# Gathers of table rows, with a wait for all of them after every sixth

**Trace summary.** The page is one execution under the profiler, slowest core; times in us unless marked ns, Lnnn a source line. Parts: engine busy times, 40 slices in busy tenths (PEclk is TensorE's granted clock), DMA queues, the critical chain, the costliest instruction groups (busy, mean ns, idle before and its releaser), DMA issues.

```text
span 386.0 us, 5551 instructions
## 1 busy us (share of the span) xinstructions
PE 381.6 (99%) x1797; PEld 326.6 (85%) x1798; DVE 334.1 (87%) x358; ACT 258.0 (67%) x450; POOL 283.6 (73%) x309
## 2 busy tenths in 40 slices
PE   8999999999999999999999999999999999999997
PEld 5888888888888888888888888888888886767764
DVE  7979999989789796997969979698799999698853
ACT  6999967677366673865757656776568679661353
POOL 5777777777777777777777777777777777777770
PEclk9999999999999999999999999999999999999999
DMA  7541134221511116111152111511124111011100
GB/s 223 138 148 30 29 87 138 29 28 15 199 28 29 28 14 201 26 28 29 14 200 28 28 28 27 190 26 27 28 49 169 19 15 14 13 17 14 16 13 4
DMA packets 17125, 23.03 MB, mean 60 GB/s; under 512 B 6245, under 2 KB 16183, under 8 KB 16186
## 3 DMA queue, kind: packets, MB, share of 16 engines
q1 hardware_dynamic: 7560, 17.62, 14.0%
q0 software_dynamic: 9536, 5.05, 10.3%
HBM read 22.61 MB, written 0.04 MB: 59 GB/s over the span
## 4 chain that ended last, share of the span: by engine, by line
PE 95%; ACT 2%; DMA 1%; DVE 1%; issue 1%; SPq 0%; DVEq 0%; ACTq 0%
PE cand L899 45%; PE cand L902 44%; PE bank_b L946 1%; PE cand L946 1%; PE bank_b L921 1%; DMA stage<-tabs 1%; PE bank_b L956 1%; PE bank_b L962 1%; PE cand L956 1%; ACT gates L726 1%; ACT high L693 0%; PE bank_b L1085 0%; PE bank_a L921 0%; ACT h L778 0%; PE cand L962 0%
## 5 line engine op out<-in xcount | busy, mean ns | idle before, releaser
L373 POOL DMA_INDIRECT rows<-table,row_idx x293 | 277.7, 948 | 91.2 <-issue 68.0
L899 PE MATMUL cand<-high,gates 128*128 128x462 f32 x826 | 310.1, 375 | 0.3 <-DVE gates L467 0.3
L902 PE MATMUL cand<-low,gates 128*128 128x462 f32 x826 | 307.9, 373 | 0.0
L899 PEld LDWEIGHTS cand<-high,gates 128*128 128x128 f32 x826 | 155.8, 189 | 25.1 <-issue 6.9
L902 PEld LDWEIGHTS cand<-low,gates 128*128 128x128 f32 x826 | 155.4, 188 | 18.6 <-issue 0.7
L500 DVE TENSOR_REDUCE picks<-masked 128x66 f32<-128x924 f32 x56 | 107.6, 1921 | 1.9
L492 DVE TENSOR_TENSOR masked<-cand,mask 128x924 f32<-128x924 f32 x58 | 64.8, 1118 | 29.3 <-PE cand L902 28.4
L726 ACT ACTIVATE gates<-distance,one 128x512 fp32r<-128x512 bf16 (+1 forms) x128 | 83.4, 703 | 0.0
L718 ACT ACTIVATE distance<-codes,minus_key 128x512 bf16<-128x512 f16 (+1 forms) x119 | 77.8, 704 | 0.1
L706 ACT COPY bank_b<-high 128x462 f32<-128x462 f32 x47 | 25.8, 549 | 52.9 <-DVE low L479 51.9
L467 DVE TENSOR_SCALAR gates<-bank_a,key_of 128x512 fp32r<-128x512 f32 (+1 forms) x82 | 56.0, 736 | 0.0
(11 more groups left out here) (114 smaller groups left out, 113.9 us busy)
## 6 DMA issues: line engine op xcount, KB each, us to landing
stage<-tabs SPq DMA_DIRECT2D x7, 1617.0 KB, 7.0
rows<-table,row_idx POOLq DMA_INDIRECT x293, 2.4
codes<-codes_dram SPq DMA_DIRECT2D x27, 128.0 KB, 3.0
stage<-tabs SPq DMA_DIRECT2D x7, 231.0 KB, 4.2
idx_raw<-sparse SPq DMA_DIRECT2D x1, 208.0 KB, 5.8
w_sb<-w2t SPq DMA_DIRECT2D x1, 128.0 KB
dense_sb<-dense_cols SPq DMA_DIRECT2D x1, 120.0 KB
x_and_y<-dense_rows SPq DMA_DIRECT2D x1, 112.0 KB
```

The source lines that it names most:

```text
L373: pool.indirect_dma_start(out=to, out_offset=None, in_=table[:, :], in_offset=bass.IndirectOffsetOnAxis(ap=row_idx[:, at:at + 1], axis=0), ...
L899: first = nc.tensor.matmul(to, gate, high[f % 2][:, k, :], start=(k == 0), stop=False)
L902: last = nc.tensor.matmul(to, gate, low[f % 2][:, k, :], start=False, stop=(k == CHUNKS - 1))
```

**Timings so far.**

- time, median of 3 runs: 387.82 us (387.79 to 387.82)
- the profiled execution: 387.78 us, its span 386.0 us
- TensorE matmul, busy: 381.6 us (99%)
- VectorE, busy: 334.1 us (87%)
- GpSimd, busy: 283.6 us (73%)
- ScalarE, busy: 258.0 us (67%)
- granted TensorE clock: 1.0 of full speed
- DMA, mean: 60 GB/s

**Task.**

```python
sp_emb = emb_tables[fidx, sp_input]                 # 2048 x 26 x 32
lin_vals = lin_tables[fidx, sp_input, 0]
lin_output = ds_input @ lin_w.T + lin_b + jnp.sum(lin_vals, axis=1, keepdims=True)
s = jnp.sum(sp_emb, axis=1)
bi_pooled = 0.5 * (s * s - jnp.sum(sp_emb * sp_emb, axis=1))
x = jnp.concatenate([bi_pooled, ds_input], axis=1)
h = jax.nn.relu(x @ w1.T + b1)                      # 256
h = jax.nn.relu(h @ w2.T + b2)                      # 128
out = jax.nn.sigmoid(h @ fw.T + fb + lin_output)
```

**Modification.** In GpSimd's loop, ahead of gather n (counted over all tiles) a wait is added where n is a multiple of six, but not among the last five gathers after the first of them. It waits until gather n - 1, and with it all that were issued into the same buffer's semaphore, has landed: `landed_at` gives the ring slot of gather n - 1 and the value that its semaphore then has. The gathers themselves, their order and their buffers stay as they are.

```diff
+    def landed_at(n):
+        t = max(u for u in range(TILES) if sum(GF[:u]) <= n)
+        return t % RING, 16 * (n + 1 - sum(GF[u] for u in range(t) if u % RING != t % RING))
...
                     if begun_until(n) > 0:
                         pool.wait_ge(half_tile_begun, begun_until(n))
                         pool.nop(nofuse=True)
+                    if n >= 6 and n % 6 == 0 and not (t == LAST and g > SPLIT):
+                        slot, count = landed_at(n - 1)
+                        pool.wait_ge(gathered[slot], count)
+                        pool.nop(nofuse=True)
                     at = t * F + F - GF[t] + g
```

**Effect.** Run time went up by 24.9%.

The changed kernel takes 484.48 us (482.45 to 487.38, 9 runs) against 387.82 us, a ratio of 1.249 (95% interval 1.246 to 1.252). Its profiled execution has a span of 482.2 us, 96.2 us more than before.

What follows compares the result with a forecast made beforehand. The prediction took GpSimd's back-to-back gathers, without slack, to bound the kernel beside TensorE. It summed 388 + 62 (48 waits at 1.3 us) + 8 (table loads) + 2 (TensorE's clock) = 460 us, range 446 to 485 us.

Steps and rivals of the forecast that it cites:

- GpSimd is a bound beside TensorE's 99%: Whole kernel: 298 gathers at a pitch of 1.25 us fill 372.5 us, so GpSimd bounds it as well as TensorE.
- No slack: GpSimd's gathers, 4.1 to 376.14 us: never held back by the pacing wait, so the last gather's end sets the kernel's end.
- A wait costs the landing less one pitch, 1.1 us: At each of 48 added waits: landing 2.35 us after the gather's start, less the 1.25 us pitch, costs 1.1 us.
- the other reading: At each added wait: landing counts from the instruction's end, so a wait costs 2.3 us; time near 505 us.
- Restarting GpSimd costs 0 to 0.3 us: After each of 48 waits: 0 to 0.3 us on top of 1.1 us, estimated 1.3 us per wait, 62 us in all.
- Waits that meet a table load, 8 us: Where a wait falls into a table load of 1617 KB, 7.0 us each, it costs more; 8 us in all.
- A colder TensorE at the end, 2 us: At the kernel's end: pauses may lower TensorE's clock, adding some 2 us.
- A way to no loss: Gathers after a drain run faster, giving back 1.1 us; their lead covers early waits; time stays 388 us; same 0.02.

**Why the prediction was right in its cause and short in its size.**

The main cause is that GpSimd, whose gathers run back to back through the whole kernel, stands idle 48 times until its newest gather has landed. Each of these 48 waits is called a drain here; the gaps that they make grow from 0.30 to 2.17 us in the median, 97.95 us in all, and the last gather starts 97.94 us later. With the same 48 waits put on a gather six places back the kernel took 387.83 us, as before the change. The forecast was 460 us in a range of 446 to 485 us, and 484.48 us lies inside it by half a microsecond. That it does is luck: with the largest restart that was allowed for, 0.3 us, the terms add up to 465 us, and no term explains a time near 485 us.

- *GpSimd is a bound beside TensorE's 99%.* Right, and it decides the direction. The sign of it was the pitch, 1.25 us from one gather's start to the next: the 298 starts, 297 pitches or 371.3 us, fill the time from 4.1 us to 376 us (372.0 us). "No slack" was a little off: the kernel now ends 8.1 us after the start of the last gather, and before it was 9.9 us, so GpSimd had about 1.7 us to spare. With waits that cost nothing the last gather once started 1.25 us late and the span was still 386.1 us.
- *A wait costs the landing less one pitch, 1.1 us.* Right. ScalarE used the rows of the last gather 2.37 us after that gather's start. The landing counts from the start of the instruction; the other reading, in which it counts from the end and a wait costs 2.3 us, with a time near 505 us (its terms add up to 508), fell. When each wait let one gather stay in flight, the usual gap shrank to 0.96 us, 0.66 above 0.30, where 0.60 was worked out. The Trainium skill, "DMA: Bandwidth & Descriptors", section "Anatomy of one DMA — SWDGE (gpsimd) path", puts the fixed cost of such a transfer at about 2.0 us and most of it on completion, not on setup. These traces agree with the size, 2.37 us with the start of the reader in it, and can't part the completion into its pieces.
- *Restarting GpSimd costs 0 to 0.3 us.* Wrong, and this term holds the miss. It was put so low without a measured row. It takes 0.75 us, so that a drain costs 1.87 us and not 1.3: 48 x 1.87 = 89.8 us in place of 62. Of the 0.75 us, 0.45 is the nop that carries the wait: without it the kernel took 464.08 us and the gap was 1.71 us. Two more nops per wait made 486.62 us, 2.1 us more, so it is not the number of instructions. The kernel before could not show it: there the gap is 0.30 us also ahead of gathers that first wait, on a nop, for TensorE to have begun a certain half tile, but no gap was longer, so those waits were always met, and waits that are met cost nothing, as the 387.83 us show.
- *Waits that meet a table load, 8 us.* Right in the sum, 8.2 us, but with luck, as only half of it has the cause that was given. Six gaps were over 3 us; three of them, 4.9 us above the usual gap together, waited for a gather that began within 7.0 us of the issue of a load of 1617 KB, and the other three, 4.0 us, did not. The size depends on which waits meet a load: with a drain at every twelfth gather it was 10.3 us on 24 waits, and with one gather left in flight, where a wait met each of the seven table loads, it was over 23 us.
- *A colder TensorE at the end, 2 us.* Wrong in sign: the stretch behind the last gather became 1.7 us shorter. TensorE's clock did fall, to 0.84 on average after 360 us, and its busy time grew by 20 us, in time that GpSimd left free: behind the last gather's start the clock was 0.91 on average with 48 drains and 1.00 with 24, and the stretch took 8.12 and 8.15 us.
- *A way to no loss: the gathers after a drain run faster and give its time back.* No: the gaps between drains stayed at 0.30 us and a gather at 0.945 us.

In sum: 386.0 + 89.8 + 8.2 - 1.7 = 482.3 us, the measured span being 482.2 us.

Left open: what lengthened the waits that met no table load, three of 48 in the changed kernel and five of 48 with one gather left in flight. One of them came back: ahead of gather 228 (the first is gather 0) the gap was 3.52 us in the changed kernel, 3.04 us without the nops and 4.08 us with three, but of the usual length with a drain at every twelfth gather and with one gather left in flight. Nor do the runs tell why the wait costs 0.45 us more on an instruction of its own.

**What to carry to other kernels.**

A queue that is fed back to back can be a bound even where its engine counts as 73% busy; compare count times pitch with the span. A wait for the newest transfer costs its landing less one pitch plus a restart, each time, and the price of the restart can't be read from waits that were already met. If the number in flight must be limited, wait for a transfer some places back: six back cost nothing here. A wait that leaves one gather in flight cost a third of the full drain where it met no load, but 53 us in all against 97 us, as more of these waits met one.

**What the runs showed of the hardware that was not expected.**

- After a drain, a wait carried by a nop ahead of the gather starts the gather 0.45 us later than the same wait without the nop (gaps of 2.17 and 1.71 us); two further nops cost under 0.05 us together (2.1 us over 48 drains). Where the wait is for a gather six places back, already landed, 48 waits and nops cost nothing (387.83 us).
- Behind a gather that was issued during a load of 1617 KB, the gap that a drain makes was up to 5.4 us (with a drain at every twelfth gather) in place of 2.2 us.
- TensorE's granted clock was 1.00 while it ran without pauses and 0.84 to 0.93 on average in the stretches with pauses of up to 13 us.
